# A transformer block with window attention and 16 experts on one core: first loads, the stage before the routed tiles, and the end in a new order, and the mask as one full-width product per bank

**Profile.** One profiled execution on the slowest core, in us unless ns is written; L12 is line 12 of the kernel. 1 busy time (PEld: TensorE's weight loads), 2 busy tenths in 40 slices (PEclk: granted clock), 3 DMA queues, 4 the chain that ended last, 5 costly groups with the idle time before them and its releaser, 6 DMA issues.

```text
span 451.2 us, 11694 instructions
## 1 busy us (share of the span) xinstructions
PE 389.4 (86%) x4806; PEld 280.7 (62%) x4806; DVE 274.0 (61%) x514; ACT 120.5 (27%) x261; POOL 134.9 (30%) x139
## 2 busy tenths in 40 slices
PE   3698999799889898979669893899999999999973
PEld 0556777576768686857544362677777777764452
DVE  1367879769697979997864788222222222221596
ACT  1111122311313121211013244133333333341430
POOL 6200104021030303020257782034333343441442
PEclk9998999979999999997869898899999999999988
DMA  8015762968662634335012252133333332104812
GB/s 295 26 49 129 229 100 82 229 239 185 172 167 82 137 113 109 113 83 125 3 47 100 100 188 103 48 97 102 105 102 97 100 104 67 55 8 139 281 49 93
DMA packets 53067, 52.45 MB, mean 116 GB/s; under 512 B 22148, under 2 KB 48045, under 8 KB 52406
## 3 DMA queue, kind: packets, MB, share of 16 engines
q1 hardware_dynamic: 40976, 28.81, 24.8%
q0 software_dynamic: 4528, 12.40, 9.2%
q10 hardware_dynamic: 7510, 10.49, 6.8%
HBM read 28.75 MB, written 20.79 MB: 110 GB/s over the span
## 4 chain that ended last, share of the span: by engine, by line
PE 62%; DVE 20%; issue 11%; DMA 2%; POOL 2%; ACT 1%; SPq 0%; ACTq 0%; DVEq 0%; POOLq 0%
PE bank L1329 13%; PE bank L1344 9%; PE bank L1270 9%; PE bank L1111 7%; PE bank L1171 4%; PE bank L1150 4%; DVE second_region L755 3%; PE bank L1280 3%; PE bank L1313 2%; PE bank L1337 2%; PE bank L1159 2%; DVE region L732 2%; PE bank L1087 2%; DMA first_region<-wmod 1%; PE bank L1142 1%
## 5 line engine op out<-in xcount | busy, mean ns | idle before, releaser
L495 POOL DMA_INDIRECT yrows<-second_region,sloti x47 | 46.2, 984 | 88.5 <-ACT second_region L639 87.8
L1013 DVE COPY second_region<-bank 128x256 f32<-128x256 f32 x47 | 19.9, 424 | 83.4 <-PE bank L1313 83.4
L1329 PE MATMUL bank<-region,second_region 128*128 x188 | 64.3, 465 | 0.4 <-DVE second_region L1013 0.4
L1344 PE MATMUL bank<-w,second_region 88*128 x188 | 48.6, 380 | 1.1 <-ACT second_region L634 1.1
L442 POOL TENSOR_TENSOR rstd2s<-ve,cft 128x2 f32<-128x2 f32 x8 | 5.6, 706 | 141.0 <-DVE ve L778 141.0
L1270 PE MATMUL bank<-xT_region,sw 128*128 128x512 f32 (+1 forms) x96 | 45.2, 630 | 0.0
L1171 PEld LDWEIGHTS bank<-region 128*32 128x32 f32 x2048 | 34.2, 159 | 12.8 <-issue 11.3
L1171 PE MATMUL bank<-region 128*32 128x16 f32 x2048 | 36.1, 215 | 6.6 <-issue 5.5
L755 DVE RECIPROCAL second_region<-bank 128x256 f32<-128x256 f32 x16 | 28.1, 1754 | 20.3 <-PE bank L1177 20.2
L1329 PEld LDWEIGHTS bank<-region,second_region 128*128 128x128 f32 x188 | 32.0, 190 | 12.8 <-issue 2.5
L460 POOL DMA_INDIRECT hslots<-hx,posi x32 | 34.4, 1074 | 12.7 <-issue 9.3
(11 more groups left out here) (155 smaller groups left out, 615.7 us busy)
## 6 DMA issues: line engine op xcount, KB each, us to landing
second_region<-hslots SPq DMA_DIRECT2D x47, 128.0 KB, 2.0
hslots<-zeros ACTq DMA_DIRECT2D x5, 1024.0 KB, 5.4
region<-vd SPq DMA_DIRECT2D x32, 128.0 KB, 4.4
region<-yrows SPq DMA_DIRECT2D x16, 256.0 KB, 6.2
modb<-moddram SPq DMA_DIRECT2D x8, 384.0 KB, 4.3
w<-w2T POOLq DMA_DIRECT2D x4, 704.0 KB, 10.2
xs<-x SPq DMA_DIRECT2D x8, 256.0 KB, 7.0
region<-second_region SPq DMA_DIRECT2D x64, 32.0 KB, 2.3
```

The costliest lines, as they stand in the source:

```text
L495: gp.indirect_dma_start(yrows, bass.IndirectOffsetOnAxis(ap=sloti[:, s:s + 1], axis=0), yo[:, s % RING, :], None, bounds_check=TOPK * T - ...
L1013: dve.tensor_copy(rT[:, s % 2].rearrange("p c t -> p (c t)"), RTP).then_inc(rT_s, 1)
L1329: last = pe.matmul(UP(s), rT[:, s % 2, c, :], w13[:, c, bass.ds(experts[s], 1), :], start=c == 0, stop=c == C - 1)
L1344: last = pe.matmul(YP(s), hT2[0:IH, s % 2, k, :], w2[:, k, bass.ds(experts[s], 1), :], start=k == 0, stop=k == 1)
```

**Old kernel.**

| stretch (us) | what runs | PE | DVE | ACT | POOL | PE clock | DMA share |
|---|---|---|---|---|---|---|---|
| 0 to 12 | first loads | 3.75 | 1.99 | 1.50 | 8.43 | 1.00 | 0.86 |
| 12 to 24 | first q, k, modulation | 9.10 | 3.07 | 2.21 | 1.86 | 1.00 | 0.05 |
| 24 to 36 | first scores | 12.00 | 9.29 | 1.62 | 0.00 | 1.00 | 0.27 |
| 50 to 205 | attention | 139.44 | 132.56 | 34.13 | 26.54 | 0.97 | 0.60 |
| 205 to 225 | last batch | 15.56 | 16.54 | 2.25 | 2.98 | 0.80 | 0.19 |
| 225 to 245 | last batch, shared expert | 14.45 | 10.61 | 4.78 | 12.45 | 0.83 | 0.19 |
| 245 to 270 | shared expert, ranking | 23.04 | 20.27 | 9.65 | 19.27 | 0.89, 1.00 | 0.29, 0.54 |
| 270 to 410 | routed tiles | 129.45 | 42.67 | 50.55 | 49.97 | 0.98 | 0.26 |
| 430 to 440 | end | 6.86 | 9.82 | 2.14 | 4.61 | 0.83 | 0.16 |

**Task.**

```python
mod = (_silu(c) @ wmod).reshape(8, 6, 1, -1)
sa, ca, ga, sb, cb, gb = (mod[:, k] for k in range(6))
ga, gb = (sign(g) * maximum(abs(g), 0.25) for g in (ga, gb))

h = _layernorm(x) * (1 + ca) + sa
q, k, v = split_heads(h @ qkv_w.T)
attn = einsum('bhnd,bhmd->bhnm', q, k) * 8 ** -0.5
m = _local_mask(8, 256)                  # 0 outside the window of 8
attn = softmax(where(m != 0, attn * m, -inf))
x = x + ga * (einsum('bhnm,bhmd->bhnd', attn, v) @ proj_w.T + proj_b)

h = _layernorm(x) * (1 + cb) + sb
scores = sigmoid(h @ gate_w.T)           # 16 experts
topv, topi = top_k(scores, 2)            # weights divided by their sum
y = mlp(h, sw1, sw2, sw3)                # shared expert
for e in range(16):
    y = y + mlp(h, w1[e], w2[e], w3[e]) * weight_of(e)   # 0 unless chosen
x = x + gb * y
```

**Modification.**

- First loads: a semaphore for each of the loads in place of one for four; 30 products on a constant tile (`WARM`) before the first real one; the three modulation products stand together before the first layernorm is turned; half of the first `qbd` transfers are started by ScalarE; layernorm statistics of batch 1 come after the modulation rows. The loads of the shared weights and of `w2` stand one iteration later.
- Attention: per half one mask product of 128 columns by 512 per bank in place of eight of 32 columns; `SM` comes before `ZP` with a semaphore of its own, and is kept in the score bank.
- Between: the first shared product stands before the last projection, the fourth before `count(1)`; the one-hots of the tiles stand before the shared results; `FIRST` is 6.
- End: one shared product stands ahead of the last routed `down`; the shared result is added to the routed sum, and VectorE multiplies by `gb` once per batch, in place of GpSimd (routed part) and VectorE (shared part).

```diff
+WARM = 30
...
-        SM = [bank[2][:, u * 512 + D:u * 512 + 2 * D].rearrange("p (c t) -> p c t", c=C) for u in range(U)]
+        SM = [SP[u][:, 0:D].rearrange("p (c t) -> p c t", c=C) for u in range(U)]
...
+        def pair(n):
+            return bank[(n + (n >= SK * AHEAD)) % 2]
...
# sync: spread_q
-                for h in range(GH):
+                for h in range(GH // 2 if b == 0 else GH):
                     sp.dma_start(qbd[h:P:GH, :, h, :], qT[h:P:GH, :, :]).then_inc(q_e, 16)
...
# gpsimd: main
+                if it == 1:
+                    load_shared()
+                elif it in (2, 3):
+                    load_second(it - 2)
                 if not first:
                     rstd2(it - 1)
                 if after > 1:
                     rstd1(it + 2)
                 if not first:
                     modulated(it - 1)
-                if it == 0:
-                    load_shared()
-                elif it < 3:
-                    load_second(it - 1)
...
-            FIRST = 4
+            FIRST = 6
...
# gpsimd: after give(s)
-            for b in range(B):
-                gp.wait_ge(f_b, b + 1)
-                v = yk[:, 0, U * b:U * b + U, :]
-                gp.tensor_tensor(v, v, gbb[:, b, :].unsqueeze(1).to_broadcast([P, U, D]),
-                                 ALU.mult).then_inc(f_c, 1)
...
# scalar
             scaled_h(0)
             keep_q(0)
+            act.wait_ge(pads, 4)
+            act.wait_ge(q_s, 1)
+            for h in range(GH // 2, GH):
+                act.dma_start(qbd[h:P:GH, :, h, :], qT[h:P:GH, :, :]).then_inc(q_e, 16)
             keep_k(0)
...
# vector
+            warm = S[:, 0, 0, :].bitcast(BF16)
+            dve.memset(warm, 1.0).then_inc(warm_s, 1)
...
             def over_sum(it, u):
                 n = U * it + u
-                wait(dve, z_p, n + 1)
+                wait(dve, sm_p, n + 1)
                 dve.reciprocal(rsum[:, u], SM[u]).then_inc(z_r, 1)
                 wait(dve, z_r, n + 1)
+                wait(dve, z_p, n + 1)
                 wait(dve, pr_p, n - U + 1)
                 dve.tensor_tensor(OT[:, u], ZP[u], rsum[:, u], ALU.mult).then_inc(o_s, 1)
...
             times_b(5)
+            tile_onehot()
             bases(0)
             lane_onehot(0)
             bases(1)
             lane_onehot(1)
-            tile_onehot()
             who()
+            gates()
...
+            def with_shared(t):
+                dve.wait_ge(f_b, t // U + 1)
+                dve.wait_ge(sy_p, t + 1)
+                dve.tensor_tensor(yk[:, 0, t], YP(t), yk[:, 0, t], ALU.add).then_inc(sy_s, 1)
+
+            def modulated_y(b):
+                dve.wait_ge(f_b, b + 1)
+                if b >= AHEAD * GT // U:
+                    dve.wait_ge(sy_s, U * b + U)
+                v = yk[:, 0, U * b:U * b + U, :]
+                dve.tensor_tensor(v, v, gbb[:, b, :].unsqueeze(1).to_broadcast([P, U, D]), ALU.mult).then_inc(f_c, 1)
...
# tensor
+            warm = S[:, 0, 0, :].bitcast(BF16)
+            pe.wait_ge(warm_s, 1)
+            for k in range(WARM):
+                pe.matmul(M0[:, 0:2 * P], warm[:, 0:P], warm, start=True, stop=True)
             pe.wait_ge(c_silu, 1)
...
             modulate(0)
-            pe.wait_ge(ld_w, 64)
+            modulate(1)
+            pe.wait_ge(ld_cf, 16)
             pe.wait_ge(mod_c, 1)
             for k in range(4):
                 last = pe.transpose(M1[:, k * B:(k + 1) * B], modrow[:, k * P:(k + 1) * P], ident[0:B, 0:B])
             last.then_inc(modT_p, 1)
+            modulate(2)
...
# scores
+                for half in range(2):
+                    pe.matmul(SP[u][:, half * 512:(half + 1) * 512], identb,
+                              addmask[:, u, 2 * half:2 * half + 2].unsqueeze(2).to_broadcast([P, 2, GH, 2 * QB]),
+                              start=True, stop=False, skip_group_check=True)
                 for turn in range(2):
-                    for o in range(G):
-                        half = (o + turn) % 2
-                        pe.matmul(SP[u][KB * o:KB * (o + 1), half * 512:(half + 1) * 512], identb[:, KB * o:KB * (o + 1)],
-                                  addmask[:, u, 2 * half:2 * half + 2].unsqueeze(2).to_broadcast([P, 2, GH, 2 * QB]),
-                                  start=True, stop=False, skip_group_check=True)
...
# times_v: the product with octets (SM, sm_p) now stands ahead of that with the values (ZP, z_p)
...
# main, last batch
+                if not after:
+                    pe.wait_ge(ld_sw, 32)
+                    pe.wait_ge(ga_s, TT - 1)
+                    up_shared(0)
                 project(it, 1)
...
             turn_x(0)
+            pe.wait_ge(ld_qkv, 16)
             make_q(0)
             make_k(0)
-            modulate(1)
-            modulate(2)
             make_v(0)
...
-            up_shared(0)
             up_shared(1)
             turn_h(B - 1)
             gate(B - 1)
             up_shared(2)
+            up_shared(3)
             count(1)
-            up_shared(3)
...
                 turn_hidden(s)
+                if s == NS - 1:
+                    up_shared(SK * AHEAD)
```

More of the change, by code:

```diff
@@ L230, in build @@
         LG = M1[:, C * P:C * P + U * E].rearrange("p (u e) -> p u e", u=U)
+        def pair(n):
+            return bank[(n + (n >= SK * AHEAD)) % 2]
         def SA(n):
-            return bank[n % 2][:, 0:GT * P]
+            return pair(n)[:, 0:GT * P]
         def SB(n):
-            return bank[n % 2][:, 512:512 + GT * P]
+            return pair(n)[:, 512:512 + GT * P]
         UPS = 3
@@ L281, in build @@
         ld_y = [sem(f"ld_y{k}") for k in range(B)]
-        f_a, f_b, f_c, f_d = (sem("f_" + n) for n in "abcd")
-        ld_c, ld_w = (sem("ld_" + n) for n in ("c", "w"))
+        f_a, f_b, f_c, f_d, f_e = (sem("f_" + n) for n in "abcde")
+        ld_c, ld_cf, ld_qkv, ld_cb, ld_wp = (sem("ld_" + n) for n in ("c", "cf", "qkv", "cb", "wp"))
+        warm_s = sem("warm_s")
         ld_x = [sem(f"ld_x{k}") for k in range(B)]
@@ L295, in build @@
         s_p, s_m, s_t, s_mx, s_sub = (sem("s_" + n) for n in ("p", "m", "t", "mx", "sub"))
-        pt_p, pt_s, z_p, z_r, o_s, pr_p, ga_s, x1_s = (sem(n) for n in (
-            "pt_p", "pt_s", "z_p", "z_r", "o_s", "pr_p", "ga_s", "x1_s"))
+        pt_p, pt_s, sm_p, z_p, z_r, o_s, pr_p, ga_s, x1_s = (sem(n) for n in (
+            "pt_p", "pt_s", "sm_p", "z_p", "z_r", "o_s", "pr_p", "ga_s", "x1_s"))
         st_out = sem("st_out")
@@ L432, in load_second @@
                     gp.dma_start(w2[:, k, e:e + E // 2, :], w2T[:, k, e:e + E // 2, :]).then_inc(ld_w2, 16)
-            gp.wait_ge(ld_w, 64)
+            gp.wait_ge(ld_cf, 16)
             def rstd1(b):
@@ L500, in _ @@
                 give(s)
-            for b in range(B):
-                gp.wait_ge(f_b, b + 1)
-                v = yk[:, 0, U * b:U * b + U, :]
-                gp.tensor_tensor(v, v, gbb[:, b, :].unsqueeze(1).to_broadcast([P, U, D]),
-                                 ALU.mult).then_inc(f_c, 1)
         @block.scalar
         def _(act):
-            act.dma_start(cft[:, :], cf).then_inc(ld_w, 16)
-            act.dma_start(wqkv[:, :, :], wqkvT.rearrange("(c p) n -> p c n", p=P)).then_inc(ld_w, 16)
+            act.dma_start(cft[:, :], cf).then_inc(ld_cf, 16)
+            act.dma_start(wqkv[:, :, :], wqkvT.rearrange("(c p) n -> p c n", p=P)).then_inc(ld_qkv, 16)
             act.wait_ge(ld_c, 16)
             act.activation(csig[:, :, :], cts[:, :, :], ACT.Exp, scale=-1.0).then_inc(c_exp, 1)
-            act.dma_start(cbt[:, :], cb).then_inc(ld_w, 16)
-            act.dma_start(wpj[:, :, :], projT.rearrange("(c p) n -> p c n", p=P)).then_inc(ld_w, 16)
+            act.dma_start(cbt[:, :], cb).then_inc(ld_cb, 16)
+            act.dma_start(wpj[:, :, :], projT.rearrange("(c p) n -> p c n", p=P)).then_inc(ld_wp, 16)
             act.wait_ge(pads, 1)
@@ L648, in _ @@
                     result(s - 1)
+            silu_g(SK * AHEAD)
             result(NS - 1)
@@ L658, in scaled_y @@
                 last.then_inc(f_a, 1)
-            for n in range(SK * AHEAD, SK * GROUPS):
+            for n in range(SK * AHEAD + 1, SK * GROUPS):
                 silu_g(n)
-                if n >= SK * AHEAD + 2:
-                    scaled_y(n - SK * AHEAD - 2)
-            for b in range(SK * (GROUPS - AHEAD) - 2, B):
+                if n >= SK * AHEAD + 3:
+                    scaled_y(n - SK * AHEAD - 3)
+            for b in range(SK * (GROUPS - AHEAD) - 3, B):
                 scaled_y(b)
@@ L708, in _ @@
             dve.tensor_copy(modT[:, :, :], M1[:, 0:4 * B]).then_inc(modT_s, 1)
-            ln1_stats(1)
-            ln1_apply(1)
             dve.wait_ge(mod_p, 3)
@@ L727, in _ @@
             last.then_inc(g_fin, 1)
+            ln1_stats(1)
+            ln1_apply(1)
             def by_window(it, u):
@@ L948, in lane_onehot @@
                 dve.tensor_tensor(lane_oh[k], lane.unsqueeze(1).to_broadcast([P, TT, P]),
```

(87 more changed lines are left out.)

**Effect.** New time over old: 0.9695, so faster.

The changed kernel takes 440.57 us as the median of 10 runs (436.54 to 447.2), beside 452.7 us of the kernel before (451.69 to 457.07); the ratio is 0.9695, 95% interval 0.9651 to 0.9739, or 13.8 us less. It is faster, by half of the 26 us forecast, and near the upper end of the range given.

What follows compares the result with a forecast made beforehand. The prediction took the chain of waits as the bound, with the change acting on it at start (6 us), attention (10), middle (6) and end (6): 28, taken as 26 off 456 for losses at the joints, so 430 us, range 419 to 441.

Steps and rivals of the forecast that it cites:

- First loads: 6 us predicted: At the start: TensorE busy beforehand, late modulation off the path and two issuers for q; 6 us less in all.
- Full rate for the first products: At the start: with TensorE busy beforehand, the first modulation, q and k products run at full rate; about 3 us less.
- two issuers for the first spread of q: At the start: two issuers for the first spread of q take another 2 us off.
- Attention: 10 us predicted: In attention: reciprocal and value products overlap, 1.8 us less per batch; masks save 0.2 per half; taken as 1.3 for 8 batches.
- Middle: 6 us predicted: Between attention and routed tiles: shared products fill TensorE's waits and the one-hot leaves the chain; 6 us less.
- The two fillers: In the middle: first shared product fills TensorE's wait for the last projection (3 to 4 us), the fourth 2 us before the count.
- the one-hot of 1.65 us leaves the chain: In the middle: the one-hot, 1.65 us long, would no longer lie on the chain of waits.
- Placement of the rows on GpSimd: In the middle: row placement on GpSimd may then end last; the gain there was put at 6 us.
- End: 6 us predicted: At the end: VectorE binds; its last sums become shorter and one shared product moves ahead; 6 us less.
- one shared product moves ahead: At the end: one shared product is done earlier, part of the 6 us there; no size of its own.
- shorter sums on VectorE: At the end: the last sums, up to 1.27 us each where GpSimd multiplies beside them, become shorter; part of 6 us.
- The way to no gain that was named: Moved weight loads delay modulation rows 5 us in three batches, TensorE lacks slack, later stages wait: about 458 us; slower 0.02.

**Why the prediction was half right.**

**The main cause.** The gain comes from the first loads and the attention part. The trace of the changed kernel is 14.3 us shorter than that of the kernel before, and 13.6 of them are there at attention's last reciprocal (214.60 against 228.19 us); in another execution of the same kernel it is 9.2 of 8.8 us. With these two parts alone the kernel took 442.3 us, 9.3 less than the kernel before on the same chip (ratio 0.9794, 0.9711 to 0.9877). The forecast of 26 us less counted 16 for these two and 12 for middle and end, with 2 taken off. The first figure came to 9 to 14, the second to almost nothing.

**The time lies in the range by luck.** The range of 419 to 441 us stood for 15 to 37 us off a kernel of 456. The gain was smaller than the least of that. The 440.57 us still fall inside, by 0.4 us, because the kernel before itself came out at 452.7 us and not at 456; when the change was measured once more its median was 442.31 us.

**First loads: 6 us predicted, at the start more, at the end not by themselves.** Full rate for the first products, the late modulation off the path and two issuers for the first spread of q were all seen: four modulation products take 1.88 us (3.57 before), 16 of q and k 3.69 (6.36 before; the 1.73 us that the forecast gives for eight a batch later is the chain's figure, the timeline has 1.89 to 1.99), the eight transfers of the spread are issued within 2.9 us (5.1 before), and with this part alone the first reciprocal came 8.65 us earlier. What each of the three is worth was not tried. The step that failed was to add this to the end. With this part alone the kernel took 454.74 us, beside 453.45: of the 8.65 us only 0.55 were left at batch 3. Transfers take them. When the 1.5 MB of `w13` and the 2.8 MB of `w2` were sent some batches later, the DMA engines fell from 0.96 busy to 0.35 between 75 and 92 us, the period into batch 2 from 31.6 to 24.7 us, and batch 3 came 9.9 us earlier than before; the kernel took 449.6 us beside 451.86, since the same transfers then slowed batches 5 and 6.

**Attention: 10 us predicted; about right in two of the later batches.** The sums ahead of the values take away VectorE's 2.1 us of waiting per batch ahead of the reciprocal. With this part alone the kernel took 447.17 us, beside 453.45, and two of the later batches 21.4 and 21.6 us where each had taken 23.4: about 1.9 us, near the 1.8 predicted from the overlap of reciprocal and value products. The miss is in the count of batches, 1.3 us for each of eight. Up to batch 3 the transfers set the pace, and that part alone gained 1.6 us there; the last two periods were no shorter (23.7 and 27.2 us, 23.5 and 27.4 before). In the changed kernel TensorE was busy 24.7 to 24.9 of 25 us between 125 and 175 us, so its lack of slack, which the forecast named, is likely the next limit.

**Together more than the sum is not shown.** None and 5.7 us became 9.3, but the intervals (1.2 to 10.1 us for attention alone, 5.6 to 13.1 for both) overlap. With first loads alone and with attention alone the batches from 0 to 3 took 82.9 and 76.1 us (74.8 before); with both 78.4, and with three of the parts 76.0 and 77.2. The changed kernel itself took 73.0 us in one execution and 79.1 in another. The slower of these was 1.2 us ahead still at the second reciprocal of batch 2. Then the last 40 of 64 score products come late, here in the slower and then in the faster execution:

```profile
105.57 2.36 PE L1188 MATMUL bank<-region,second_region 64*32 64x128 f32 x40 [2.60 <-issue]
```

```profile
101.31 1.30 PE L1188 MATMUL bank<-region,second_region 64*32 64x128 f32 x40 [0.28 <-issue]
```

TensorE stands still for 2.60 us there and not for 0.28, and its granted clock is 0.68 from 95 to 100 us and 0.50 from 105 to 110, where the faster execution shows 1.00 in both. How the burst falls on the batches decides some 6 us in one and the same kernel, as much as lies between the kernels that hold both parts, so these differences can't be put down to the parts. That the burst takes the head start is shown by moving it; why it costs now more and now less was not settled.

**Middle: 6 us predicted, no gain seen.** With this part alone the kernel took 454.6 us beside 453.45 (ratio 1.0053, 1.001 to 1.0096), and the stage from the last reciprocal to the first routed product was 57.9 us long, 57.6 before. The two fillers did what was forecast: TensorE's waits of 4.40 us for the last projection and of 1.96 us before the count are gone in the changed kernel, and the second layer of the shared expert begins 30.3 us after the last reciprocal, where it began 34.3 us after it. The step that failed is "the one-hot of 1.65 us leaves the chain". It is VectorE's own work, VectorE is on the chain there, and moving it ahead of the shared results leaves TensorE without a free bank. The timeline before:

```profile
262.50 7.95 PE L1280 MATMUL bank<-sw,second_region 128*128 128x256 f32 x36
...
281.33 2.69 PE L1288 MATMUL bank<-second_region,xT_region 128*128 128x94 bf16 x32 [7.10 <-DVE second_region L955]
```

The timeline of the changed kernel:

```profile
244.87 2.76 PE L1324 MATMUL bank<-sw,second_region 128*128 128x256 f32 x12
248.23 1.71 DVE L962 TENSOR_TENSOR second_region<-cft,posf 128x1504 bf16<-128x1504 f32 x1
249.97 1.73 DVE L964 TENSOR_TENSOR second_region<-second_region,cft 128x1504 bf16<-128x1504 bf16 x1
251.62 0.61 DVE L965 TENSOR_SCALAR second_region<-second_region,cft 128x1504 bf16<-128x1504 bf16 x1
252.14 0.42 DVE L986 TENSOR_TENSOR second_region<-bank,gbb 128x256 f32<-128x256 f32 x1
252.61 7.13 PE L1324 MATMUL bank<-sw,second_region 128*128 128x256 f32 x24 [4.98 <-DVE second_region L986]
...
255.58 0.42 DVE L986 TENSOR_TENSOR second_region<-bank,gbb 128x256 f32<-128x256 f32 x1 [1.77 <-PE bank L1324]
...
266.70 2.69 PE L1332 MATMUL bank<-second_region,xT_region 128*128 128x94 bf16 x32 [3.18 <-DVE xT_region L958]
```

TensorE waits 4.98 us, runs the next products slower, with 0.63 of the clock granted from 252.6 to 257.2 us (1.00 for the same products before), and VectorE waits 1.77 us for it in turn. A later wait of TensorE, ahead of the products with the one-hots, fell from 7.10 to 3.18 us. Together it is 26.9 us from the start of the second layer to the first routed product, 23.3 before. What was gained ahead of the second layer was lost behind it.

Placement of the rows on GpSimd, the limit that the forecast feared, did not end last, but it came onto the chain. The change has GpSimd scatter six tiles of rows (`FIRST`, four before) ahead of its work for the last batch's layernorm. VectorE has the input ready at 220.73 us, and GpSimd comes to it only at 222.78, right behind the sixth scatter; before, GpSimd was the one to wait there, 1.18 us.

```profile
222.78 0.73 POOL L449 TENSOR_TENSOR rstd2s<-ve,cft 128x2 f32<-128x2 f32 x1
223.54 0.79 DVE L794 TENSOR_SCALAR h<-xs,mv,rstd2s 128x256 f32<-128x256 f32 x2 [2.81 <-POOL rstd2s L449]
...
225.84 1.12 PE L1242 MATMUL bank<-cft,hx 128*128 128x128 f32 x4 [3.05 <-DVE hx L908]
```

Some 2 us are lost to that order. What four scatters would give back beside the rest of the middle was not tried.

**End: 6 us predicted, none seen.** With this part alone the kernel took 453.55 us beside 453.45. The step that failed is "one shared product moves ahead". It fills a gap, but TensorE has next to none there: it waits 0.56 us ahead of the last routed `down`, and the eight products put in take 3.60 us. TensorE then works without a pause through the 48 products of the shared expert's first layer, and the chain of waits goes through them, before:

```profile
406.92 20.62 PE bank L1270 x48
427.54 0.02 issue
427.56 0.59 ACT second_region L600
```

and with the change:

```profile
391.19 3.44 PE bank L1261 x8
394.62 0.87 PE bank L1386 x4
395.49 17.18 PE bank L1261 x40
412.67 0.02 issue
412.69 0.59 ACT second_region L605
```

The last of them ends 140.9 us after the first routed product, 141.8 before: 0.8 us gained. The filler also holds the last scatter back, and the loads of the routed results start 127.2 us after the first routed product, where it was 124.7; but neither is on the chain. The forecast's other term, shorter sums on VectorE, was seen, and was used up. The sums with the shared results take 0.42 us each in place of 0.42 to 1.27, but VectorE now does the multiplications by `gb`, 0.68 us for a batch, and has six of the eight routed sums left behind the last silu, five before. From that silu to the end it is 24.2 us, 23.6 before. TensorE waits for VectorE's order there, as it did before for 3.14 us:

```profile
419.38 7.14 PE L1324 MATMUL bank<-sw,second_region 128*128 128x256 f32 x24 [4.12 <-DVE region L1053]
...
424.03 0.42 DVE L1053 TENSOR_TENSOR region<-bank,region 128x256 f32<-128x256 f32 x1 [1.63 <-PE bank L1324]
```

VectorE reaches the first shared sum only behind five routed ones, TensorE stands still 4.12 us for it, and runs on at a granted clock of 0.80 (420 to 437 us).

**The way to no gain that was named.** It rested on weight loads that start later. They don't: in GpSimd's order the program lines moved past a loop boundary only, and the first `w2` load still follows directly on the rows of batch 0 that GpSimd finishes (rows from 73.59 us for 1.34 and the load at 74.87 before the change; rows from 65.39 for 1.36 and the load at 66.70 with it). The burst of transfers was the right place to fear, with loads that stay where they are.

**What to carry to other kernels.**

A head start is worth what is left of it behind the next stretch that another resource paces: look for the first stretch with the DMA engines near 0.9 busy, and move transfers out of it that are needed late, as spread out as their need allows. When work is moved out of the way on the engine that the chain runs through, it only changes place; ask what waits behind the new place. A filler is worth the gap that it fills and not its own length: before it is put in, look how long the engine waits there, and whether it works without a pause from there on. Before two kernels are compared by their landmarks, look how far two executions of one kernel lie apart.

**What the runs showed of the hardware.**

TensorE can stand still in the middle of a group of products that wait for no engine, with the first loads alone for 1.79 and 3.69 us with the DMA engines 0.92 busy. The stops keep their place in the program and change their length: ahead of the last 11 of 16 sums in batch 2 it was 3.69 us there, and 0.96 us with the expert weights late and the DMA engines 0.35 busy; ahead of the last 40 of 64 score products in batch 3 it was 2.60 and 0.28 us in two executions of the changed kernel. The page has instruction traffic on the DMA engines beside the data; its part on DMA queues, for the changed kernel (packets, MB, share of the 16 engines' span):

```profile
q8 instruction: 39, 0.64, 0.6%
```

That is about 16 KB for each packet. The Trainium skill, "Runtime: NRT & Kernel Launch", section "Instruction fetch mechanics", says that an engine's instructions are streamed by DMA in blocks of 16 KiB; the packet size here agrees. That these waits are for instruction blocks behind the data is likely, and was not tried by itself.

The granted clock on the page does not show the slow start. It is 1.00 over the first 24 us both before and after the change, while the four first modulation products took 3.57 us before and 1.88 with 30 products on a constant tile ahead of them. There the rate is read from the durations.

The four kernels that hold both the first loads and the attention part are alike up to the first reciprocal (35.73 to 36.40 us) and differ by up to 5.4 us at that of batch 3 (108.71 to 114.10). The changed kernel alone lies at 108.71 us in one execution and at 115.05 in another: under the burst of transfers two executions of one program come to differ by some microseconds.
